# Parameters loaded as rows, tile 0 in pieces, and tile 1's statistics moved in the start of a convolution kernel

### What is the reference?

```python
def _gn(v, G=32, eps=1e-05):          # 64 channels: a group is 2 channels of one image
    ...
    return ((g - m) / jnp.sqrt(s + eps)).reshape(v.shape)

def L0(x):                            # x is gn(x) here
    residual = x
    h = sign(x)
    h = depthwise_conv3x3(h, sign(dw_weight))
    h = bn1(prelu(h, a1))
    h = sign(h)
    h = einsum('bchw,oc->bohw', h, sign(pw_weight))
    h = bn2(prelu(h, a2))
    return h + residual

def L1(x):                            # x is gn(x) here
    filters = einsum('bchw,oc->bohw', x, W) + b     # 64 -> 64*9
    return sum over the 9 taps of (3x3 patch of x) * filters

x = x + L0(_gn(x))                    # x: (32, 64, 56, 56) float32
x = x + L1(_gn(x))
```

### Which lines change?

The ten parameters are loaded as rows of one tile, ten partitions by 128, three on SyncE's queue and seven on ScalarE's, and a TensorE matmul with the identity turns them into ten columns. Tile 0 of x is loaded and summed in halves, and its signs are made in four pieces, each of which a job of the convolution waits for. W is loaded behind tile 1 of x, and is turned after tile 0's convolution, through the convolution's PSUM bank. The shuffle of tile 0's mean stands ahead of the constants in VectorE's list. For tile 1, VectorE sums x and its squares in place of ScalarE, and the steps of its statistics have new places; its ratio stands at unit 3 (g = 36 - 33) in place of unit -32.

```diff
-        prm = raw[:, RAW - 10:RAW]
+        centred = prod[:, 1, 0:4, :].rearrange("p k n -> p (k n)")
...
+        def row(eng, n, v):
+            eng.dma_start(prm_rows[n:n + 1, :].rearrange("o (s c) -> o s c", s=2),
+                          v.rearrange("(o c) -> o c", o=1).unsqueeze(1).broadcast_to([1, 2, C])).then_inc(rows_in, 16)
...
         def _(sp):
+            for n, v in ((1, gam1), (4, var1), (9, var2)):
+                row(sp, n, v)
             sp.dma_start(dw_raw, ...)
             sp.dma_start(pw_raw, ...)
-            sp.dma_start(xb[:, 0, :], x_t[0]).then_inc(x_loaded[0], 16)
+            sp.dma_start(xb[:, 0, 0:NPIX // 2], x_t[0, :, 0:NPIX // 2]).then_inc(x_first, 16)
+            sp.dma_start(xb[:, 0, NPIX // 2:NPIX], x_t[0, :, NPIX // 2:NPIX]).then_inc(x_loaded[0], 16)
+            sp.dma_start(xb[:, 1, :], x_t[1]).then_inc(x_loaded[1], 16)
             sp.dma_start(w_raw...
...
         def _(pool):
-            for n, v in enumerate((a2, gam2, bet2, mu2, var2)):
-                pool.dma_start(prm[:, 5 + n:6 + n], v.rearrange("(o c a) -> o c a", o=1, a=1).broadcast_to([2, C, 1])).then_inc(bn2_in, 16)
...
         def _(pe):
+            pe.wait_ge(ident32_ready, 1)
+            pe.wait_ge(rows_in, 16 * 10)
+            pe.matmul(tap_ps[:, 0, 0, 0:10], prm_rows[:], ident_f32[0:10, 0:10], start=True, stop=True).then_inc(prm_turned, 1)
...
-                if j == 0 and taps.start == 0:
+                if t.first and taps.start == 0:
+                    pe.wait_ge(signs_part, j + 1)
+                elif j == 0 and taps.start == 0:
                     pe.wait_ge(signs_done, t.count(1, 1))
...
-            turn_w()
             for g in units:
+                if once("turn_w", g):
+                    turn_w()
...
         def _(act):
-            for n, v in enumerate((a1, gam1, bet1, mu1, var1)):
-                nc.scalar.dma_start(prm[:, n:n + 1], v.rearrange("(o c a) -> o c a", o=1, a=1).broadcast_to([2, C, 1])).then_inc(bn1_in, 16)
+            for n, v in ((0, a1), (2, bet1), (3, mu1), (5, a2), (6, gam2), (7, bet2), (8, mu2)):
+                row(nc.scalar, n, v)
...
+            def sum0_first(t):
+                for part, ready in ((SUM0, x_first), (SUM0_B, x_loaded[0])):
+                    half = slice(part // SUM0_B * NPIX // 2, (part // SUM0_B + 1) * NPIX // 2)
+                    act.wait_ge(ready, 16)
+                    acts(unused[:, half], xb[:, 0, half], ACT.Copy, scale=-1.0 / N_GROUP, accum_out=s_(t, part)).then_inc(sum0_half, 1)
+                act.wait_ge(sum0_half, 2)
+                acts(s_(t, SUM0), s_(t, SUM0), ACT.Identity, bias=s_(t, SUM0_B)).then_inc(sum0_done, 1)
...
                 if t.first:
-                    act.wait_ge(pads_ready, 8)
+                    act.wait_ge(pads_ready, 4)
+                    for n, (a, z) in enumerate(((0, 16), (16, 30), (30, 44), (44, H))):
+                        done = acts(signs[:, 0, 1 + a:1 + z, 1:1 + WD], rows3(xb[:, 0, :])[:, a:z, :], ACT.Sign,
+                                    bias=s_(t, NM0)).then_inc(signs_part, 1)
...
         def _(dve):
+            def sum0(t):
+                dve.wait_ge(x_loaded[t.x_slot], t.rounds())
+                v.tensor_scalar(centred, xb[:, t.x_slot, :], -1.0 / N_GROUP, None, ALU.mult, ALU.add,
+                                accum_out=s_(t, SUM0)).then_inc(sum0_done, 1)
+            def square0(t):
+                then(v.tensor_scalar(centred, xb[:, t.x_slot, :], s_(t, NM0), None, ALU.add))
+                v.scalar_tensor_tensor(centred, centred, 1.0, centred, ALU.mult, ALU.mult,
+                                       accum_out=s_(t, SQ0)).then_inc(sq0_done, 1)
...
-            dve.wait_ge(bn1_in, 16 * 5)
-            dve.wait_ge(bn2_in, 16 * 5)
+            dve.wait_ge(prm_turned, 1)
+            then(v.tensor_copy(prm[:], tap_ps[:, 0, 0, 0:10]))
...
+            mean0(Tile(0))
             dve.wait_ge(rs_ready, 1)
...
-            mean0(Tile(0))
-            copy_w()
             for g in units:
+                if once("bias", g):
+                    dve.wait_ge(w_in, 16 * 2)
+                    v.tensor_copy(bias[:], b_raw).then_inc(bias_ready, 1)
+                if once("copy_w", g):
+                    copy_w()
...
- 1: {'sum0': -78,
-     'mean0': -75,
-     'sign0': -70,
-     'square0': -70,
-     'var0': -72,
-     'rstd0': -71,
-     'scales0': -70,
-     'inv_z': -69,
-     'ratio': -68,
+ 1: {'sum0': -96,
+     'mean0': -95,
+     'sign0': -79,
+     'square0': -80,
+     'var0': -80,
+     'rstd0': -80,
+     'scales0': -78,
+     'inv_z': -33,
+     'ratio': -33,
...
+PROLOGUE = {"bias": -58, "turn_w": -47, "copy_w": -46}
```

More of the change, by code:

```diff
@@ L59, in preact_involution_kernel @@
         ob = sb("ob", [P, 2, QP], F32)
-        st = sb("st", [P, RING, 28], F32)
+        st = sb("st", [P, RING, 29], F32)
+        prm_rows = sb("prm_rows", [10, P], F32)
+        prm = sb("prm", [P, 10], F32)
         ident = sb("ident", [P, P], FP16)
@@ L78, in preact_involution_kernel @@
         dws = sb("dws", [P, KK], F32)
-        RAW = KK * C + C + 2 * KK + 10
+        RAW = KK * C + C + 2 * KK
         raw = prod[:, 0, 0, 0:RAW]
@@ L100, in preact_involution_kernel @@
         SUM0, SH0, NM0, SQ0, SHV0, VAR0, RP0, R0, ZS, ZB, INVZ, RATIO, NEG_ZS, HALF_B = range(14)
-        SUM1, SH1, NM1, SQ1, SHV1, VARIANCE1, RP1, QS, QB, B4, INV1, QS_ZS, MEAN1, CEN1 = range(14, 28)
+        SUM1, SH1, NM1, SQ1, SHV1, VARIANCE1, RP1, QS, QB, B4, INV1, QS_ZS, MEAN1, CEN1, SUM0_B = range(14, 29)
         sums = sb("sums", [P, 2, JOBS], F32)
@@ L112, in p_ @@
             return prm[:, n:n + 1]
-        signed_in, bn1_in, bn2_in, w_in = sem("signed_in"), sem("bn1_in"), sem("bn2_in"), sem("w_in")
-        ident_ready, pads_ready, half_ready = sem("ident_ready"), sem("pads_ready"), sem("half_ready")
+        signed_in, rows_in, w_in, prm_turned = sem("signed_in"), sem("rows_in"), sem("w_in"), sem("prm_turned")
+        ident_ready, ident32_ready, pads_ready, half_ready = sem("ident_ready"), sem("ident32_ready"), sem("pads_ready"), sem("half_ready")
+        x_first, sum0_half, signs_part = sem("x_first"), sem("sum0_half"), sem("signs_part")
         pool_set, dve_set, act_set = sem("pool_set"), sem("dve_set"), sem("act_set")
@@ L183, in quarter, with dve_sums @@
             return t.n * QUARTERS + qq
+        def dve_sums(t):
+            return t.n == 1
         def on_pool(g):
@@ L214, in rows3, with once @@
             return ap.rearrange("p (a b) -> p a b", b=WD)
+        def once(place, g):
+            return PROLOGUE[place] == g
+        def row(eng, n, v):
+            eng.dma_start(prm_rows[n:n + 1, :].rearrange("o (s c) -> o s c", s=2),
+                          v.rearrange("(o c) -> o c", o=1).unsqueeze(1).broadcast_to([1, 2, C])).then_inc(rows_in, 16)
         block = ctx.enter_context(nc.Block())
@@ L225, in _ @@
             sp.dma_start(b_raw, b.rearrange("(c k) -> c k", k=KK).unsqueeze(0).broadcast_to([2, C, KK])).then_inc(w_in, 16)
-            for n in range(1, X_RING):
+            for n in range(2, X_RING):
                 sp.dma_start(xb[:, n, :], x_t[n]).then_inc(x_loaded[n], 16)
@@ L265, in _ @@
         def _(pool):
+            pool.memset(ident_f32[:], 0.0).then_inc(pool_set, 1)
+            pool.memset(ident[:], 0.0).then_inc(pool_set, 1)
             pool.memset(minus_half[:], -0.5).then_inc(pool_set, 1)
-            pool.memset(ident[:], 0.0).then_inc(pool_set, 1)
-            for n, v in enumerate((a2, gam2, bet2, mu2, var2)):
-                pool.dma_start(prm[:, 5 + n:6 + n], v.rearrange("(o c a) -> o c a", o=1, a=1).broadcast_to([2, C, 1])).then_inc(bn2_in, 16)
             pool.memset(pw_block[:], 0.0).then_inc(half_ready, 1)
-            pool.wait_ge(pool_set, 2)
+            pool.wait_ge(pool_set, 3)
+            pool.affine_select(out=ident_f32[:], in_=ident_f32[:], compare_op=ALU.not_equal, fill=1.0, base=0,
+                               pattern=[[-1, P]], channel_multiplier=1).then_inc(ident32_ready, 1)
             pool.affine_select(out=ident[:], in_=ident[:], compare_op=ALU.not_equal, fill=1.0, base=0,
@@ L364, in turn_w @@
             def turn_w():
-                pe.wait_ge(bias_ready, 1)
+                pe.wait_ge(w_in, 16 * 2)
+                pe.wait_ge(ab_done, JOBS)
                 for k in range(KK):
@@ L369, in turn_w @@
                         own = slice(side * C, side * C + C)
-                        last = pe.matmul(tap_ps[own, 1, k // 8, (k % 8) * C:(k % 8) * C + C], w_raw[own, k * C:k * C + C],
+                        last = pe.matmul(dw_ps[own, k // 8, (k % 8) * C:(k % 8) * C + C], w_raw[own, k * C:k * C + C],
                                          ident_f32[own, own], start=True, stop=True)
@@ L392, in unit @@
                 wait_slot("tap", g)
+                if g == 0:
+                    pe.wait_ge(w_copied, 1)
                 for half in range(2):
@@ L404, in depthwise @@
             def depthwise(t, j, taps):
```

(46 more changed lines are left out.)

### What did one profiled run look like?

How to read it: one execution, slowest core, us unless ns; L and a number is a source line. 1 busy time by engine, 2 the same in 40 slices (tenths; PEclk the granted TensorE clock), 3 DMA queues, 4 the chain that set the end, 5 groups by cost and what they waited for, 6 DMA issues and landing times.

```text
span 792.9 us, 18732 instructions
## 1 busy us (share of the span) xinstructions
PE 614.2 (77%) x7975; PEld 249.4 (31%) x7975; DVE 677.5 (85%) x982; ACT 496.5 (63%) x612; POOL 629.2 (79%) x424
## 2 busy tenths in 40 slices
PE   0061886989889898989888987988898989898880
PEld 0030332333333343424333333333242333332220
DVE  0411597999989998989998998999899989999998
ACT  2077587776776858586867677685858676725000
POOL 2000159688989899999989798989999999989996
PEclk9996799999999999999999999999999999999996
DMA  6201458789898989889898988898898898887882
GB/s 150 112 1 29 125 94 175 198 181 246 178 229 177 231 188 215 202 191 232 190 241 183 231 172 229 180 232 188 220 202 189 231 192 174 170 179 160 190 174 89
DMA packets 40309, 142.12 MB, mean 179 GB/s; under 512 B 5538, under 2 KB 13730, under 8 KB 38178
## 3 DMA queue, kind: packets, MB, share of 16 engines
q0 software_dynamic: 17296, 75.89, 52.3%
q1 hardware_dynamic: 22280, 65.03, 25.5%
q10 hardware_dynamic: 650, 0.00, 0.0%
HBM read 26.03 MB, written 25.69 MB: 65 GB/s over the span
## 4 chain that ended last, share of the span: by engine, by line
POOL 53%; DMA 24%; issue 9%; ACT 5%; DVE 5%; PE 3%; ACTq 1%; POOLq 0%
DMA prod<-prod 21%; POOL prod L332 11%; POOL prod L326 11%; POOL ob L341 9%; POOL prod L299 6%; POOL prod L319 5%; POOL prod L311 4%; POOL prod L308 4%; DMA prod<-in_L_conv_bn_var_dram 3%; POOL st L286 2%; ACT unused L467 2%; PE dw_ps L417 2%; DVE prod L746 1%; ACT ab L467 1%; POOL st L284 1%
## 5 line engine op out<-in xcount | busy, mean ns | idle before, releaser
L401 PE MATMUL tap_ps<-q,w_t 64*64 64x392 f32 x2304 | 486.1, 510 | 51.5 <-DVE prod L746 18.1
L746 DVE SCALAR_TENSOR_TENSOR prod<-tap_ps,bias,q 128x784 f32<-128x784 f32 x480 | 474.7, 1027 | 25.8 <-PE tap_ps L401 23.4
L401 PE MATMUL tap_ps<-mirror,w_t 64*64 64x392 f32 x2304 | 479.8, 510 | 0.0
L401 PEld LDWEIGHTS tap_ps<-q,w_t 64*64 64x64 f32 x2304 | 149.0, 134 | 274.6 <-DVE prod L746 188.6
L467 ACT ACTIVATE ab<-dw_ps,col 128x784 bf16<-128x784 f32 x128 | 121.0, 995 | 90.1 <-PE dw_ps L417 90.1
L417 PE MATMUL dw_ps<-signs,dw_diag 64*64 64x392 bf16 x2304 | 134.3, 337 | 10.5 <-ACT ab L467 8.4
L341 POOL TENSOR_TENSOR ob<-prod 128x784 f32<-128x784 f32 x63 | 142.2, 2257 | 0.2 <-POOL prod L332 0.2
L326 POOL TENSOR_TENSOR prod<-prod 128x784 f32<-128x784 f32 x63 | 135.2, 2146 | 8.4 <-DMA prod<-prod 8.2
L401 PEld LDWEIGHTS tap_ps<-mirror,w_t 64*64 64x64 f32 x2304 | 136.1, 134 | 0.4 <-issue 0.4
L332 POOL TENSOR_TENSOR prod<-prod 128x784 f32<-128x784 f32 x63 | 133.0, 2111 | 0.0
L299 POOL DMA_DIRECT2D prod<-prod x63 | 80.1, 1271 | 56.5 <-DVE prod L746 56.5
(11 more groups left out here) (106 smaller groups left out, 445.4 us busy)
## 6 DMA issues: line engine op xcount, KB each, us to landing
prod<-prod POOLq DMA_DIRECT2D x63, 1176.0 KB, 10.5
xb<-in_x_dram SPq DMA_DIRECT2D x16, 1568.0 KB, 11.1
out_dram<-ob SPq DMA_DIRECT2D x64, 392.0 KB, 7.4
mirror<-q SPq DMA_DIRECT2D x128, 101.5 KB, 2.4
prod<-in_L_conv_W_dram SPq DMA_DIRECT2D x1, 288.0 KB
prod<-in_L_conv_pw_weight_dram SPq DMA_DIRECT2D x1, 32.0 KB
prod<-in_L_conv_prelu_a_dram ACTq DMA_DIRECT2D x1, 0.5 KB
prod<-in_L_conv_dw_weight_dram SPq DMA_DIRECT2D x1, 4.5 KB
```

Source lines behind the costliest of these rows:

```text
L401: mm = pe.matmul(rows3(tap_ps[to, slot, side, 0:CH]), w_t[own, k, :], moving, start=True, stop=True)
L746: v.scalar_tensor_tensor(place.rearrange("p j (a b) -> p j a b", b=WD), psum.rearrange("p j (a b) -> p j a b", b=WD), s_(t, B4) if k == 4 ...
```

### How long did it take before?

| | |
|---|---|
| median of three runs | 799.73 us |
| profiled execution | 794.74 us, span 792.9 us |
| VectorE (DVE) busy | 677.5 us, 85% |
| GpSimd (POOL) busy | 629.2 us, 79% |
| TensorE (PE) busy | 614.2 us, 77% |
| ScalarE (ACT) busy | 496.5 us, 63% |

### What happened to the run time?

Change in run time: -2.9%.

| | before | after |
|---|---|---|
| median | 797.54 us (four runs, 794.51 to 801.39) | 772.29 us (four runs, 772.14 to 774.02) |
| profiled execution | 794.74 us, span 792.9 us | 772.17 us, span 770.3 us |
| first product starts | 87.55 us | 62.58 us |
| first store is issued | 122.50 us | 99.13 us |

The ratio of the times is 0.9706, with a 95% interval of 0.9673 to 0.9738: the change made the kernel 25 us faster by the medians, and 22.6 us between the two profiled executions. Nearly all of that is in place when the first product starts (25.0 us earlier); the first store is 23.4 us earlier, the end 22.6.

The account below looks back on a forecast made before the run. A chain of waits in the first 88 us, before VectorE's first product, was taken to decide, with the steady part (VectorE 85% busy) unchanged: 799.7 - 23.3 - 7 + 1.5 = 771 us, range 763 to 781.

Parts of the forecast that it names:

- First link: Kernel start, up to reading the convolution's outputs: parameters as rows in by about 10 us, reading near 23.5, 23 us earlier.
- x was said to set the start: Tile 0's start: half sums of about 1.5 us each, the later ending near 15 to 16, signs from 16.5 us.
- Second link: Before VectorE's first product: with tile 1's ratio later, it starts about 1.5 us after the first tap, 7 us more saved.
- fall where it idles: Tile 1's sums and squares, about 10 us on VectorE, were to fit in its idle time.
- 1.5 us for TensorE's clock: When the products begin: 1.5 us taken off the gain for PE at the lower granted clock.

### Why was the prediction right, and where it missed?

The main cause of the faster time is the load of the ten parameters. By single elements, five parameters on ScalarE's queue were 650 packets, and the last landed at 30.7 us; as rows, seven are 28 packets, and all ten parameters are in at 10.1. VectorE's constants, the signs of tile 0 and ScalarE's reading of the convolution waited for it. With the rows alone put into the kernel before, the time fell from 796.16 to 777.08 us; with the rows alone taken out of the changed kernel it rose from 772.29 to 790.45. So 18 to 19 of the 25 us are theirs. The rest came from a shorter wait in front of VectorE's first product and from the order of the start, less what was lost again on GpSimd and at TensorE's lower clock.

- **Time and direction.** 771 us was forecast, in a range of 763 to 781, and 772.29 was measured. The forecast took off 28.7 us; the medians differ by 25.2 and the profiled executions by 22.6. The total came out close partly by luck. The gain was 3.5 us short of the forecast by the medians, but the forecast started from 799.73 us, and with a fourth run the median of the kernel before is 797.54. The terms for VectorE's sums and for TensorE's clock were too small.
- **First link: the start 23 us earlier.** This held: all parameters were forecast in by about 10 us and were (10.12), and ScalarE's reading of the convolution came 24.8 us earlier. Of these, 19.1 came with the rows alone; the other 5.7 go with the shuffle of tile 0's mean ahead of the constants and with x in halves, which no run separates. The reason given for the reading's new time was off. x was said to set the start, with signs from 16.5 us; they began at 13.81. The convolution then waited until 18.9 us for a small matmul that stands ahead of it in TensorE's list and needs VectorE's constants. By then all four pieces of the signs were done, so the trace shows no use made of the pieces.
- **Second link: 7 us from putting tile 1's ratio later in VectorE's list.** The wait between the first tap's filters and the first product did shrink, from 8.6 to 1.7 us, but not by the ratio's place: the number came true by another cause. With the ratio back in its old place the kernel took 773.87 us, and the first product moved by 0.09 us. The ratio was only the last of several steps of tile 1 ahead of the first product. In the kernel before, the shuffle of tile 1's squares in front of it (the line below) ends only 1.7 us before the product at 87.55, so the ratio's place alone could give no more than that. With the late ratio kept and tile 1's sums left on ScalarE, that shuffle held the product until 63.94 us. What freed it is that tile 1's statistics no longer pass through ScalarE's list behind `q`, the normalised tile 0.

```profile
85.67 0.15 DVE L616 STREAM_SHUFFLE st<-st 128x1 f32<-128x1 f32 x1
```

- **Tile 1's sums on VectorE "fall where it idles".** This is the step that failed in size. The forecast's sum put no cost on moving tile 1's sums and squares from ScalarE to VectorE. VectorE did idle, and needed 8.7 us for them, near the 10 forecast. (The rate named for the 10, 1.03 us for 784 elements, gives 12.4 for three passes over 3136; the middle pass took only 1.84.) But on GpSimd two operations on tile 0's variance stood on the path just then and took 5.45 us in place of 0.86, each ending with one of VectorE's passes. With VectorE's squares moved ahead by one number in the table, GpSimd was quick again, `q` came 4.6 us sooner by that alone, and the kernel took 765.39 us. So of 6.9 us won in front of the first product, 4.6 were paid back. On balance VectorE's sums brought nothing as placed: with them on ScalarE the kernel took 768.60 us; what made it 3.7 us quicker than the changed kernel isn't settled.
- **1.5 us for TensorE's clock.** Too small, and given without a working. The first four products took 5.85 us (62.58 to 68.43) in place of 3.85, 2.0 us lost: VectorE waited between them for the taps' filters, which TensorE made among tile 1's convolution, at a granted clock of 0.50 from 62 to 66 us. Before, the clock was 0.50 there too (78 to 86 us), but the long wait had let the filters of the first three get ready; what the clock alone took of the 2.0 is not shown. Another 2.0 us went in tile 0's jobs, the four parts of its convolution: from the first reading of the convolution to the last `x1` sum 20.6 us passed in place of 18.6. There the changed kernel's profiled execution has a stretch at a granted clock of 0.50 (1.2 GHz), where 24 matmuls took 2.18 us against 1.20 us before, at 1.00. Below are these matmuls, first before, then after, and the changed kernel's windows (start and end, length, then PE, PEld, DVE, ACT, POOL busy and count, granted clock, DMA share, GB/s):

```profile
53.93 1.20 PE L417 MATMUL dw_ps<-signs,dw_diag 64*64 64x392 bf16 x24 [1.55 <-ACT ab L467]
```

```profile
28.33 2.18 PE L447 MATMUL dw_ps<-signs,dw_diag 64*64 64x392 bf16 x24 [1.44 <-ACT ab L497]
```

```profile
22.00:26.00 4.00, 1.90 (x37) 1.53 (x41) 1.80 (x3) 2.76 (x7) 0.00 (x0) 0.90 0.31 132
26.00:30.00 4.00, 2.56 (x36) 1.33 (x32) 2.45 (x6) 2.77 (x3) 0.00 (x0) 0.50 0.01 4
30.00:34.00 4.00, 2.48 (x36) 1.41 (x28) 1.04 (x2) 1.81 (x3) 0.00 (x0) 0.74 0.00 0
```

At the first product the account is closed: 24.8 won at the reading of the convolution, 2.0 lost in the jobs, 4.6 lost on GpSimd, 6.9 won ahead of the product give 25.1; 25.0 was measured. Another 2.4 us went between there and the end in the profiled execution, 1.6 of them by the first store; the 2.0 of the first four products are part of this.

### What carries over to other kernels?

Load small per-channel parameters as a few contiguous rows and turn them on the chip, and put what waits for them behind what doesn't in each engine's list. Before an engine's idle time is filled with long passes, look at what the others do just then: here an idle VectorE was free, but its passes over SBUF held two tiny GpSimd operations on the path, and moving the passes earlier gave the 4.6 us back. When an instruction stands last before a delayed one, check what stands in front of it too; moving only the last may just show the next.

### What did the runs show of the hardware that was not expected?

- GpSimd operations on one element per partition took 1.82 and 3.63 us beside VectorE's float32 passes over SBUF, and 0.30 and 0.56 us without. It showed in the changed kernel, again with tile 1's ratio back in its old place (1.83 and 3.63) and with the parameters by single elements again (1.82 and 3.63). With the passes moved earlier, and with them left to ScalarE, the operations took 0.30 and 0.56 again. Not every VectorE operation did this: beside one of its products, which reads the filters from PSUM (at 101.89 us in the changed kernel, 1.03 us long), the same two operations took 0.30 us at 102.08 and 0.57 us at 102.46.
- In the stretch of tile 0's jobs the granted clock differed between kernels with nearly the same TensorE work: 0.50 from 26 to 30 us in the changed kernel and with tile 1's ratio back in its old place, and 1.00 there with tile 1's squares earlier, where the jobs ended 1.8 us sooner. The row isn't a sure sign: with tile 1's sums on ScalarE it says 1.00 from 26 to 34 us, yet 24 of the same matmuls took 2.17 us there (29.25 to 31.42), as at 0.50. Whether the edit or the execution made the difference was not tried.
